# Order of three streams around the expert pairs of a one-core mixture-of-experts layer: weight loads, shared gates, and the combining of tiles

### Which function is being tuned?

```python
def _experts_all(x, g, gb, w1, b1, w2, b2):
    y = gelu(einsum('bsd,edf->bsef', x, g) + gb, approximate=False)
    y = y * (einsum('bsd,edf->bsef', x, w1) + b1)
    return einsum('bsef,efd->bsed', y, w2) + b2
aff = sigmoid(einsum('bsd,de->bse', x, wa))
topk_p, topk_i = top_k(aff, 2)
topk_p = topk_p / sum(topk_p, axis=-1, keepdims=True)
combine = sum(one_hot(topk_i, 16) * topk_p[..., None], axis=2)
routed = einsum('bsed,bse->bsd', _experts_all(x, rg, rgb, rw1, rb1, rw2, rb2), combine)
shared = sum(_experts_all(x, sg, sgb, sw1, sb1, sw2, sb2), axis=2)
return x + shared + routed
```

### Which lines change?

SyncE issues the weights of the first two pairs as before and waits, ahead of the third pair's, until the first gather has landed. The gate half of the last shared piece is multiplied and passed through Gelu ahead of the pairs, in a bank that the second pair's down product uses afterwards; its up half stays behind the pairs. VectorE combines a tile one base sum later, where it was four base sums later.

```diff
-LAG_SUM = 4
+LAG_SUM = 1
+FIRST_LOADS = 2
...
-            return T[1][:, :] if n == LAST else S[1][:, :] if n % 2 else M[0][:, 0:512]
+            return S[1][:, :] if n % 2 else M[0][:, 0:512]
...
                 # SyncE, for each pair t
+                if t == FIRST_LOADS:
+                    sp.wait_ge(d_xr[0], 16)
                 if t >= AHEAD:
                     sp.wait_ge(v_g, t - AHEAD + 1)
                 sp.dma_start(wnow[:, t % AHEAD, :], wfirst[bass.ds(experts[t % 8], 1), :, :].rearrange("a p n -> (a p) n")
...
                 # ScalarE
-            for n in range(1, LAST):
+            for n in range(1, 2 * SH):
                 shared_gate(n)
...
                 if t == TURN:
                     combined_turned()
-            shared_gate(LAST)
...
                 # TensorE, in shared(n, gate, half)
-                    elif n == LAST:
+                    elif n == LAST and not gate:
                         pe.wait_ge(a_comb, 2)
...
                 # TensorE, ahead of the pairs
             for gate in (True, False):
                 for half in range(2):
                     shared(2, gate, half)
+            for half in range(2):
+                shared(LAST, True, half)
...
                 # TensorE, in down(t, e)
                 elif t:
-                    pe.wait_ge(a_shg, 2)
+                    pe.wait_ge(a_shg, 2 * SH)
...
                 # TensorE, behind the pairs
-            for gate in (True, False):
-                for half in range(2):
-                    shared(LAST, gate, half)
+            for half in range(2):
+                shared(LAST, False, half)
```

### Where does the old version spend its time?

How to read it: one execution, slowest core, us unless ns; L and a number is a source line. 1 busy time by engine, 2 the same in 40 slices (tenths; PEclk the granted TensorE clock), 3 DMA queues, 4 the chain that set the end, 5 groups by cost and what they waited for, 6 DMA issues and landing times.

```text
span 147.1 us, 2911 instructions
## 1 busy us (share of the span) xinstructions
PE 120.0 (82%) x763; PEld 99.7 (68%) x765; DVE 94.6 (64%) x238; ACT 70.6 (48%) x143; POOL 77.4 (53%) x121
## 2 busy tenths in 40 slices
PE   0437788658999989899944999999999999899930
PEld 0205354437767868677824999999999999688820
DVE  2877959999999557649640155755654566432593
ACT  0485686995998965256012454554234332012400
POOL 7860035686977689024374566660045677720820
PEclk9999999999999999999997799999999999999995
DMA  4997000000499321100386388886679783329635
GB/s 121 378 344 248 9 7 7 9 11 12 109 379 342 113 71 36 36 0 0 120 273 221 104 249 242 241 289 203 153 226 276 239 256 116 111 71 320 250 107 178
DMA packets 15980, 23.83 MB, mean 162 GB/s; under 512 B 4811, under 2 KB 9181, under 8 KB 15837
## 3 DMA queue, kind: packets, MB, share of 16 engines
q1 hardware_dynamic: 11197, 14.99, 33.4%
q10 hardware_dynamic: 3232, 4.46, 8.8%
q0 software_dynamic: 1536, 4.20, 8.2%
HBM read 19.44 MB, written 4.19 MB: 161 GB/s over the span
## 4 chain that ended last, share of the span: by engine, by line
PE 55%; DVE 22%; issue 10%; DMA 5%; ACT 4%; POOL 2%; DVEq 0%
PE M L840 28%; PE S L840 15%; PE T L840 7%; DVE stats L718 5%; DMA stage<-y_rows,token 4%; PE T L1049 3%; DVE wabs L628 2%; DVE stage L699 2%; DVE stats L644 2%; DVE x_sb L824 2%; DVE qT L651 2%; DVE stats L623 1%; DMA idx_sb<-idx 1%; ACT stage L504 1%; DVE stats L617 1%
## 5 line engine op out<-in xcount | busy, mean ns | idle before, releaser
L840 PEld LDWEIGHTS M<-raw,wnow 128*128 128x128 f32 x248 | 33.6, 198 | 1.4
L840 PE MATMUL M<-raw,wnow 128*128 (+1 forms) x248 | 33.8, 281 | 0.0
L785 DVE SCALAR_TENSOR_TENSOR stage<-M,wnow,stage 128x128 f32<-128x128 f32 x31 | 10.9, 350 | 20.6 <-ACT stage L546 13.3
L437 POOL DMA_INDIRECT token_out<-rr,dest x16 | 15.5, 967 | 16.3 <-DVE rr L793 14.8
L430 POOL DMA_INDIRECT stage<-y_rows,token x16 | 15.5, 971 | 13.5 <-PE T L1049 7.7
L546 ACT ACTIVATE stage<-M,wnow 128x128 f32<-128x128 f32 x31 | 11.4, 368 | 22.1 <-PE M L840 20.5
L840 PE MATMUL S<-x_sb,blk 128*128 128x256 f32 x32 | 12.7, 508 | 8.4 <-DVE blk L597 5.6
L840 PE MATMUL S<-wdown,stage 128*128 x62 | 18.5, 382 | 0.4 <-DVE rr L793 0.4
L793 DVE SCALAR_TENSOR_TENSOR rr<-S,mask,rr 128x256 f32 x31 | 15.0, 483 | 4.5 <-PE S L840 3.8
L840 PEld LDWEIGHTS S<-x_sb,blk 128*128 128x128 f32 x32 | 6.8, 241 | 11.6 <-issue 6.1
L352 POOL TENSOR_SCALAR stage<-stage,stats 128x1024 f32<-128x1024 f32 x8 | 9.0, 1124 | 9.9 <-DVE stats L624 9.9
(11 more groups left out here) (174 smaller groups left out, 227.5 us busy)
## 6 DMA issues: line engine op xcount, KB each, us to landing
wnow<-wfirst SPq DMA_DIRECT2D x31, 257.0 KB, 3.3
wdown<-wlast SPq DMA_DIRECT2D x1, 2048.0 KB, 8.7
x_sb<-x ACTq DMA_DIRECT2D x2, 512.0 KB, 6.7
raw<-w1t ACTq DMA_DIRECT2D x1, 1024.0 KB, 6.0
raw<-w2t ACTq DMA_DIRECT2D x1, 1024.0 KB, 8.7
y_rows<-y_sb SPq DMA_DIRECT2D x8, 128.0 KB, 1.7
wdown<-token_out SPq DMA_DIRECT2D x4, 256.0 KB, 5.1
wdown<-token_out ACTq DMA_DIRECT2D x4, 256.0 KB, 5.2
```

Source lines behind the costliest of these rows:

```text
L437: nc.gpsimd.indirect_dma_start(token_out, bass.IndirectOffsetOnAxis(ap=dest[:, w:w + 1], axis=0), rr[:, w, :], None).then_inc(d_sent, 16)
L785: nc.vector.scalar_tensor_tensor(gT[:, t % 3, :], M[1 - t % 2][:, 512:512 + P], wnow[:, t % AHEAD, UB:UB + 1], gl[:, t % 2, :], ALU.add, A ...
L840: return nc.tensor.matmul(o, l, r, start=start, stop=stop)
```

### How fast was the old version?

| what | value |
|---|---|
| time, median of 3 runs | 149.32 us (148.15 to 150.27) |
| the profiled execution's own time | 148.87 us |
| its span in the profile | 147.1 us |
| its mean granted TensorE clock | 0.978 of full speed |
| TensorE matmuls busy | 120.0 us (82%) |
| VectorE busy | 94.6 us (64%) |
| GpSimd busy | 77.4 us (53%) |
| ScalarE busy | 70.6 us (48%) |
| chain that ended last | TensorE 55%, VectorE 22%, issue 10%, DMA 5%, ScalarE 4%, GpSimd 2% |

### Faster or slower?

Change in run time: -3.1%.

The kernel with the change took 145.17 us (median of 4 runs, 143.46 to 146.42) beside 149.8 us for the kernel before: ratio 0.9689, 95% interval 0.9621 to 0.9757. In a second comparison, made later beside one of the experiments, the ratio was 0.9788 (0.9753 to 0.9823).

What follows compares the result with a forecast made beforehand. The prediction took the end to be set by a chain: TensorE's wait for gathers at the pairs' start, the gapless pair loop, and the tail. Less 2.5 us (start) and 2.3 us (tail), 149.3 gives 144.5 us, between 142.0 and 147.3.

Steps and rivals of the forecast that it cites:

- The start, forecast at 2.5 us: Start of the pairs, where TensorE waits for gathered rows: quicker second gather and full clock together save 2.5 us.
- the second gather land about 2 us sooner: Start of the pairs: with two weight loads in front instead of six, the second gather lands about 2 us sooner.
- just in time: Third pair's weights, issued near 76 and landing in about 3.4 us, arrive just in time.
- The clock, forecast to be saved by the gates in the idle stretch: First pairs: gates keep TensorE busy in the first idle stretch, so the halved clock (0.50) goes, worth up to 1 us.
- The tail, forecast at 2.3 us: Behind the pairs: TensorE loses 1.8 us of gates; the last operation ends about 2.3 us sooner relative to the loop's end.
- the picks, which bring every token's two results back, became the limit: Tail: the picks, issued at 131.51 and landing until about 138.5, then limit the combining.
- one or two tiles left behind the last base sum: Tail: of VectorE's three last combines, only one or two still queue behind the last base sum.
- 0.48 for each: Tail: each of VectorE's last combines is two operations of 0.48 us each.
- The way to the other side that the forecast named, about 148 us: Start and tail: gathers no quicker, third pair as late as before, half the tail's gain lost; no separate chance given.
- the held weights 5 us late: Start, in the 148 us case: held weights land 5 us after the first gather, so the third pair starts no sooner.
- VectorE blocked in order on the first picks: Tail, in the 148 us case: VectorE, waiting in order for the first picks, gives back half of the tail's gain.

### Why the prediction held, and where its steps were off

The main cause of the measured gain is a shorter tail, that is, what follows the pair loop, from the first matmul behind the last down product to the end of VectorE's last instruction: of the 4.3 us between the two traces 2.07 us came from the tail, which went from 17.77 to 15.70 us. Another 1.15 us came from the start of the pairs, from the issue of the first gather to the first matmul of the fourth pair, which went from 12.67 to 11.52 us. The remaining 1.04 us lies ahead of the first gather, where nothing was changed. That is 3.2 us for the change. A second trace of it gave 1.63 and 1.35 us, and a second comparison of the times 0.9788 of the time before, 3.1 us. The predicted 144.5 us came near the measured 145.17 partly by luck, because the first comparison's 4.6 us holds more than the change.

**The start, forecast at 2.5 us, measured at 1.15: the term that was mis-sized.** The forecast had the second gather land about 2 us sooner once only two weight loads went ahead of it, and it did: it was used about 3 us after its issue and not 5.6. The first pair began 5.4 us behind the first gather's issue (76.83 less 71.41) where it was 7.6. But from there to the fourth pair it took 6.1 us where it was 5.1. The four loads let go by the first landing went out together beside the fourth gather, which was used 5.4 us after its issue, and TensorE stood idle 1.15 us for it ahead of the third pair. With those loads but the first held until the fourth gather had landed, that gather was not waited for, the third pair began 1.5 us sooner against the first gather, and the start took 10.69 us. The forecast had looked at the held weights' own arrival, which it called just in time, and not at what they do to the gathers that are still under way. The slowest of the first six gathers took 5.5 us to land beside the burst and 3.8 us without it. The Trainium skill (DMA: Bandwidth & Descriptors, "Issuing engines are not separate DMA queues") says that transfers started by different engines run on the same 16 DMA engines and interleave; the traces agree, by these 5.5 and 3.8 us.

**The clock, forecast to be saved by the gates in the idle stretch: that step failed.** With only the last shared gates moved ahead of the pairs, they did fill 1.89 us of the wait for the gathers, yet the clock stood at 0.51 in the first pair and 0.62 in the second, as before the change (0.50 in the first). With only the weights held, TensorE idled 1.84 us at a stretch and the clock stayed at 1.00, and the start took 11.67 us, nearly the whole change's. In these traces, one for each edit, the clock went with the earlier gathers and not with the gates. It is no certain gain: in one execution of the whole change's start, with other data combined in the tail, the fourth gather was waited for 1.76 us, the clock fell to 0.50 behind it, and the start took 12.82 us, as long as before. In that execution the first weights had gone out 3.0 us ahead of the gathers, where it was 1.4 us before; with the hold left out, an execution with the same lead had a start of 9.57 us.

**The tail, forecast at 2.3 us, measured at 2.07.** Moving the gates out of it shortened it by 1.20 us alone, combining each tile one base sum behind and not four by 1.51 alone, both together by less than the sum of 2.71. As forecast, the picks, which bring every token's two results back, became the limit. With picks of other data issued before the scatters had ended, the tail of the whole change fell to 14.54 us, while the same edit in the kernel before left 17.58 of 17.77 us. The forecast that VectorE would have one or two tiles left behind the last base sum was right (two). In the trace after, VectorE's combining steps took 0.48 us alone and up to 0.84 beside GpSimd's additions, where the forecast had counted 0.48 for each. The step at 138.84 took 0.84 us while GpSimd added from 138.44 to 139.39, and the next, at 139.60, took 0.47 us with GpSimd done. The Trainium skill (SBUF — State Buffer, "SBUF: two separate sides") says that a VectorE operation with two SBUF inputs and a GpSimd operation that reads SBUF share a port pair, which the one that starts first holds for its whole instruction; the trace agrees, by these 0.84 and 0.47 us.

**The way to the other side that the forecast named, about 148 us** (gathers no quicker alone, the held weights 5 us late): the gathers were quicker, and in no trace of the whole change did a pair wait for weights. Its other half, VectorE blocked in order on the first picks, did happen (1.67 us of waiting in the trace after): against early picks the tail lost about 1.2 us, and the 2.07 us are what was left.

### What carries over to other kernels?

A transfer held back to clear the way for another must not be let go in a burst: what is behind it in the same stage (here the fourth gather) meets the whole burst. A staggered release took another 0.8 us from the start in the trace, of which the pair loop behind it gave back 0.24, and the times showed no gain. Two shortenings of the same tail add up only until the next supplier becomes the limit; making that supplier early, even with other data, shows where the limit lies (14.54 against 15.70 us here). Where an unchanged stretch varies by more than the gain, compare the stretches that were changed, cut at events that both traces show.

### What did the runs show of the hardware that was not expected?

The unchanged part of the kernel ahead of the first gather's issue, the front, took between 70.7 and 77.6 us over ten traces. TensorE's clock goes with it: the six fronts of 73 us and more all show slices at 5 to 8 tenths of the clock in them, so part of the time at the lower of its two levels (1.2 and not 2.4 GHz), and the four under 73 us show none.

The clock in the first pairs did not simply follow how much TensorE had idled ahead of them: 1.98 us of idle in a stretch of 2.69 us was followed by 0.51 with the gates moved alone, and 1.84 us of unbroken idle by 1.00 with the weights held alone (1.00 is the level of 2.4 GHz, 0.5 that of 1.2 GHz). What decides between the two was not settled here.
